# Residual stored inside the expert loop and a DRAM to DRAM adding transfer at the end, with 112 patch rows and routing by quarters

**Trace summary.** The page is one execution under the profiler, slowest core; times in us unless marked ns, Lnnn a source line. Parts: engine busy times, 40 slices in busy tenths (PEclk is TensorE's granted clock), DMA queues, the critical chain, the costliest instruction groups (busy, mean ns, idle before and its releaser), DMA issues.

```text
span 604.0 us, 12268 instructions
## 1 busy us (share of the span) xinstructions
PE 523.8 (87%) x4042; PEld 432.0 (72%) x4043; DVE 355.2 (59%) x1105; ACT 297.1 (49%) x724; POOL 154.0 (25%) x125
## 2 busy tenths in 40 slices
PE   1997878998988899999997969999999999999930
PEld 1997854544545677777664759999999999999930
DVE  0954984667565777777549824544574454455423
ACT  0006204565756555555430117676766767667610
POOL 0000222112110000000000033565556556556430
PEclk9999687999999999999997979999999999999985
DMA  8775000000000000000494011223223322322229
GB/s 222 275 241 189 0 1 1 0 1 2 1 1 1 2 22 21 22 22 21 152 426 163 0 34 21 46 40 44 48 40 42 46 46 39 46 43 41 35 26 290
DMA packets 29978, 40.95 MB, mean 68 GB/s; under 512 B 6002, under 2 KB 25752, under 8 KB 29484
## 3 DMA queue, kind: packets, MB, share of 16 engines
q1 hardware_dynamic: 17224, 26.54, 12.7%
q0 software_dynamic: 9216, 9.44, 10.7%
q10 hardware_dynamic: 3498, 4.46, 2.6%
HBM read 28.55 MB, written 11.87 MB: 67 GB/s over the span
## 4 chain that ended last, share of the span: by engine, by line
PE 65%; DVE 12%; DMA 12%; issue 4%; ACT 4%; SPq 1%; DVEq 0%; POOLq 0%; ACTq 0%
PE bank L1126 16%; DMA arena<-in_xwin_dram 7%; PE bank L741 5%; PE scores_ps L1100 5%; PE bank L1100 5%; PE bank L836 3%; PE scores_ps L1104 3%; PE bank L1104 3%; DMA planes<-place_a,place_c 3%; PE scores_ps L914 2%; DVE arena L1328 2%; PE bank L974 2%; PE bank L1081 2%; DVE rows L1175 2%; DVE arena L1250 2%
## 5 line engine op out<-in xcount | busy, mean ns | idle before, releaser
L1126 PE MATMUL bank<-arena,vx 128*128 x576 | 106.2, 335 | 0.0
L428 POOL DMA_INDIRECT planes<-place_a,place_c x48 | 78.0, 1624 | 92.7 <-ACT place_a L720 70.8
L1126 PEld LDWEIGHTS bank<-arena,vx 128*128 128x128 f32 x576 | 92.3, 190 | 5.7
L690 ACT ACTIVATE arena<-arena 128x1158 f32 x48 | 56.0, 1169 | 62.2 <-ACT vx L702 35.0
L415 POOL DMA_INDIRECT rows<-x_rows,place_c x48 | 47.6, 992 | 101.6 <-DVE place_c L1559 87.2
L1732 DVE TENSOR_TENSOR place_a<-bank,place_a 128x192 f32<-128x192 f32 x48 | 17.1, 357 | 79.2 <-PE bank L1126 64.8
L702 ACT ACTIVATE vx<-scores_ps,arena 128x128 f32<-128x128 f32 x144 | 39.7, 375 | 24.3 <-PE scores_ps L1104 24.3
L702 ACT ACTIVATE vx<-bank,arena 128x128 f32<-128x128 f32 x144 | 39.7, 374 | 15.1 <-PE bank L1104 15.1
L741 PE MATMUL bank<-cst,ones 128*128 128x384 f32 x106 | 40.0, 517 | 0.0
L1328 DVE TENSOR_TENSOR arena<-scores_ps,cst 128x876 f32<-128x876 f32 x32 | 34.1, 1066 | 6.9 <-PE scores_ps L917 6.6
L1100 PE MATMUL scores_ps<-vx,arena 128*128 128x128 f32 x288 | 37.3, 281 | 0.0
(11 more groups left out here) (300 smaller groups left out, 1083.7 us busy)
## 6 DMA issues: line engine op xcount, KB each, us to landing
arena<-in_w_dram SPq DMA_DIRECT2D x1, 4632.0 KB, 21.8
arena<-in_w_dram SPq DMA_DIRECT2D x1, 4608.0 KB, 14.8
arena<-in_xwin_dram SPq DMA_DIRECT2D x2, 1944.0 KB
arena<-in_wpatch_dram SPq DMA_DIRECT2D x5, 729.0 KB
planes<-zero SPq DMA_DIRECT2D x1, 2688.0 KB, 10.9
x_rows<-rows SPq DMA_DIRECT2D x8, 288.0 KB, 3.1
arena<-planes SPq DMA_DIRECT2D x4, 576.0 KB, 6.3
cst<-in_consts_dram ACTq DMA_DIRECT2D x1, 1050.0 KB, 13.2
```

Source lines behind the costliest of these rows:

```text
L428: pool.indirect_dma_start(out=planes, out_offset=bass.IndirectOffsetOnAxis(ap=to_row[:, t:t + 1].bitcast(U32), axis=0), in_=y2[:, t % 4, : ...
L690: A.activation(w1s[:, w, :], w1[:, ds(e * W1C, W1C)], ACT.Copy).then_inc(s["w1_copied"], 1)
L1126: last = nc.tensor.matmul(bank[5 + w][:, 0:D], hT[:, w, 128 * c:128 * (c + 1)], w2[:, c, ds(e0 * D, D)], start=c == 0, stop=c == FC - 1)
```

**Old kernel.**

- time, median of 3: 606.32 us (602.55 to 608.26)
- profiled execution, its own time: 606.06 us
- span of the profile: 604.0 us
- busy: PE, PEld, DVE, ACT, POOL: 87%, 72%, 59%, 49%, 25%
- mean granted TensorE clock: 0.952
- loads, 15 to 20 us: DMA share, rate: 0.80, 281 GB/s
- loads, 30 to 35 us: DMA share, rate: 0.88, 296 GB/s
- loads, 35 to 40 us: DMA share, rate: 0.78, 216 GB/s
- w1 and w2 loads, 300 to 320 us: DMA share, rate: 0.99, 423 GB/s
- stretch 356 to 360 us: granted clock: 0.50
- period of a tile in the loop, by the chain of waits: 4.57 us

**Reference program.**

```python
tokens = _patchify(_shifted_concat(x), 16)            # 5 shifts of 3 channels, 16 x 16 patches: 3840 values
normed = _layernorm(tokens, gamma, beta)
h = jnp.einsum('bnd,de->bne', normed, W) + b          # 16 x 36 x 192
h = jnp.concatenate([h, _L0_txt_ref(x_txt, ...)], axis=1)   # 16 x 164 x 192
h = h + _L0_attn_ref(_layernorm(h), ...)
x = _layernorm(h)
# feed-forward part
v = jnp.clip(x @ v_w + v_b, -3, 3)
G = bk_green_diag(-2.0 + v - 1j)                      # two recurrences along the 164 tokens
feats = jnp.stack([G.real, G.imag], axis=-1)
probs = softmax(x @ gate_w + gate_b)                  # 8 experts
topv, topi = top_k(probs, 2)                          # the two weights sum to 1
y_e = gelu(x @ w1[e] + b1[e]) @ w2[e] + b2[e]         # 192 -> 768 -> 192
h = h + sum_of_two(topv * y_topi) + bk_scale * (clip(feats, -10, 10) @ out_w + out_b)
```

**Modification.** The patch arrays are padded from 108 to 112 rows. ScalarE squares the windows in two halves, each when its own load has landed, with four buffers; VectorE folds by halves too. The token one-hots move behind the second weight shift on VectorE. GpSimd's two memsets of spare rows of `qk` move ahead of the attention set-up, and a Tanh of one column is issued early on ScalarE. In routing, `where`, `carry` and `pick` are made by quarters, the list matmuls move ahead of the `v` matmuls, 24 filler matmuls become 14 and 4, the gather indices are made straight from PSUM, and some VectorE operations change order. Rows of `x2_rows` and of the plane are laid out as in the output, so that the two have the same order. The spectral term is added two slots a tile in tiles 24 to 35, `h` is stored to the output in the loop after that, and after the last scatter one GpSimd transfer adds the plane to the output from DRAM to DRAM.

```diff
-KP = 2 * CH * WIN
+KR = 2 * CH * WIN
+KP = -(-KR // 16) * 16
...
+FEATURES = 24
...
-    x2_rows = nc.dram_tensor("x2_rows", (PLANE, D), F, kind="Internal").ap()
-    planes = nc.dram_tensor("planes", (PLANE + 4 * 128, D), F, kind="Internal").ap()
+    x2_rows = nc.dram_tensor("x2_rows", (B * L, D), F, kind="Internal").ap()
+    planes = nc.dram_tensor("planes", (PLANE + 128, D), F, kind="Internal").ap()
...
-        xsq = p0[0:KP, 0:2 * PT].rearrange("p (u n) -> p u n", u=2)
+        xsq = p0[0:KP, 0:2 * PT].rearrange("p (u n) -> p u n", u=4)
...
+            x2d = x2_rows.rearrange("(b l) n -> b l n", l=L)
 
             def store_rows(i):
                 sp.wait_ge(s["x2_ready"], 3 * (i + 1))
-                sp.dma_start(x2d[:, 3 * i:3 * i + 3, :], x2[:, i % 2]).then_inc(s[f"x2_stored{i % 2}"], 16)
+                sp.dma_start(x2d[2 * i:2 * i + 2, NI:L].rearrange("b p n -> p b n"), x2[:, i % 2, 0:2]).then_inc(s[f"x2_stored{i % 2}"], 16)
+                for b in range(2):
+                    sp.dma_start(x2d[2 * i + b, 0:NI], x2[64 * b:64 * b + NI, i % 2, 2]).then_inc(s[f"x2_stored{i % 2}"], 16)
...
-            sp.wait_ge(s["w1_copied"], TILES)
-            for j in range(4):
-                sp.wait_ge(s[f"plane_written{j}"], 4 * TILES)
-            pd = planes[0:PLANE].rearrange("(s p) n -> p s n", p=128)
-            for c in range(PARTS):
-                sp.dma_start(plane_in[:, PER * c:PER * (c + 1), :], pd[:, PER * c:PER * (c + 1), :]).then_inc(s[f"plane_in{c}"], 16)
-
+            sp.wait_ge(s["features_added"], 1)
             od = out.rearrange("(i b) l n -> b l i n", b=2)
             hv = h[:, :, :].rearrange("p (i j) n -> p j i n", j=3)
-            for c in range(PARTS):
-                sp.wait_ge(s["total_ready"], c + 1)
-                at = slice(PER // 3 * c, PER // 3 * (c + 1))
-                sp.dma_start(od[0, NI:L, at], hv[:, 0, at]).then_inc(s["out_written"], 16)
-                sp.dma_start(od[0, 0:NI, at], hv[0:NI, 2, at]).then_inc(s["out_written"], 16)
-            sp.wait_ge(s["out_written"], 64 * PARTS)
+            for b in range(2):
+                sp.dma_start(od[b, NI:L], hv[:, b]).then_inc(s["base_written"], 16)
+                sp.dma_start(od[b, 0:NI], hv[64 * b:64 * b + NI, 2]).then_inc(s["base_written"], 16)
+            sp.wait_ge(s["base_written"], 64)
...
+            pool.wait_ge(s["zero_ready"], 1)
+            pool.wait_ge(s["beta_sums"], 1)
+            pool.wait_ge(s["weff_ready"], 1)
+            P.memset(qk[64:128, 1, :], 0.0).then_inc(s["spare_cleared"], 1)
+            pool.wait_ge(s["spare_cleared"], 1)
+            P.memset(qk[64:128, 3, :], 0.0).then_inc(s["spare_cleared"], 1)
+            pool.wait_ge(s["spare_cleared"], 2)
+            pool.wait_ge(s["squares_folded"], 2 * (NK - 1))
             pool.wait_ge(s["square_sums"], 1)
...
-            pool.wait_ge(s["weff_ready"], 1)
-            P.memset(qk[64:128, 1, :], 0.0).then_inc(s["spare_cleared"], 1)
-            pool.wait_ge(s["spare_cleared"], 1)
-            P.memset(qk[64:128, 3, :], 0.0).then_inc(s["spare_cleared"], 1)
-            pool.wait_ge(s["spare_cleared"], 2)
...
+                if t == 0:
+                    pool.wait_ge(s["targets_ready"], 1)
...
+            pool.wait_ge(s["base_written"], 64)
+            for j in range(4):
+                pool.wait_ge(s[f"plane_written{j}"], 4 * TILES)
+            pool.dma_start(out.rearrange("b l n -> (b l) n"), planes[0:B * L], accum_op=ALU.add,
+                           max_dma_last_dim=8 * D * 4).then_inc(s["out_written"], 16)
+            pool.wait_ge(s["out_written"], 16)
...
-            for k in range(NK):
-                if k >= 3:
-                    act.wait_ge(s["squares_folded"], k - 2)
-                nc.scalar.activation(xsq[:, k % 2, :] if k else xss, xwin[:, k, :], ACT.Square,
-                                     scale=C("root", KP)[:, k:k + 1]).then_inc(s["squares_ready"], 1)
+                half = slice(PT // 2 * n, PT // 2 * (n + 1))
+                for k in range(NK):
+                    c = (NK - 1) * n + k - 1
+                    if k and c >= 4:
+                        act.wait_ge(s["squares_folded"], c - 3)
+                    nc.scalar.activation(xsq[:, c % 4, :] if k else xss[:, half], xwin[:, k, half], ACT.Square,
+                                         scale=C("root", KP)[:, k:k + 1]).then_inc(s["squares_ready"], 1)
...
+            nc.scalar.activation(vtok[:, 0:1], eps_t[:, :], ACT.Tanh)
...
+            keep_clock(bank[3], 14)
+            per = 2 * SLOTS // CUTS
+            for n in range(2 * SLOTS):
+                if n % per == 0:
+                    pe.wait_ge(s["pick_ready"], n // per + 1)
+                last = nc.tensor.matmul(bank[6][:, 0:2 * TILES], pick[:, n, :], carry[:, n].rearrange("p c t -> p (c t)"),
+                                        start=n == 0, stop=n == 2 * SLOTS - 1)
+            last.then_inc(s["lists_psum"], 1)
...
+            keep_clock(bank[3], 4)
...
-            keep_clock(bank[3], 24)
-            per = 2 * SLOTS // CUTS
-            pe.wait_ge(s["carry_ready"], 1)
...
+            def token_choices():
+                dve.wait_ge(s["constants_in"], 16)
+                dve.wait_ge(s["tokens_in"], 16)
+
+                ch.done(V.tensor_scalar(tokneg, tok_i, 0, 64.0, ALU.is_lt, ALU.mult))
+                ch.sync()
+                ch.done(V.tensor_tensor(tok_f, tokneg, tok_i, ALU.add))
+                ch.sync()
+                V.tensor_scalar(tok_f, tok_f, 69.0, C("tok", 70), ALU.min, ALU.is_equal).then_inc(s["onehot_ready"], 1)
+                V.tensor_copy(weff[:, :, D], C("mult", KP))
...
+                if q == 2:
+                    token_choices()
...
-            for k in range(1, NK):
-                dve.wait_ge(s["squares_ready"], k + 1)
-                if k >= 2:
-                    dve.wait_ge(s["squares_folded"], k - 1)
-                V.tensor_tensor(xss, xss, xsq[:, k % 2, :], ALU.add).then_inc(s["squares_folded"], 1)
+            for n in range(2):
+                half = slice(PT // 2 * n, PT // 2 * (n + 1))
+                for k in range(1, NK):
+                    dve.wait_ge(s["squares_ready"], NK * n + k + 1)
+                    if k >= 2:
+                        dve.wait_ge(s["squares_folded"], (NK - 1) * n + k - 1)
+                    V.tensor_tensor(xss[:, half], xss[:, half], xsq[:, ((NK - 1) * n + k - 1) % 4, :], ALU.add).then_inc(s["squares_folded"], 1)
...
+            for w in range(2):
+                dve.wait_ge(s[f"x2_stored{w}"], 24 * PAIRS)
+            per = 2 * SLOTS // CUTS
+            weight = wk[:, :, :].rearrange("p k s -> p (k s)")
+            for n in range(CUTS):
+                at = slice(per * n, per * (n + 1))
+                V.tensor_tensor(where[:, at, :], lohi_f[:, 1, at].unsqueeze(2).to_broadcast([128, per, TILES]),
+                                C("steps").unsqueeze(1).to_broadcast([128, per, TILES]), ALU.is_equal).then_inc(s["where_ready"], 1)
+                dve.wait_ge(s["where_ready"], n + 1)
+                V.tensor_tensor(carry[:, at, 0, :], where[:, at, :], C("code")[:, at].unsqueeze(2).to_broadcast([128, per, TILES]), ALU.mult)
+                V.tensor_tensor(carry[:, at, 1, :], where[:, at, :], weight[:, at].unsqueeze(2).to_broadcast([128, per, TILES]), ALU.mult)
+                V.tensor_tensor(pick[:, at, :], lohi_f[:, 0, at].unsqueeze(2).to_broadcast([128, per, 128]),
+                                C("iota128").unsqueeze(1).to_broadcast([128, per, 128]), ALU.is_equal).then_inc(s["pick_ready"], 1)
...
-            ch.done(V.tensor_tensor(where[:, :, :], lohi_f[:, 1, :].unsqueeze(2).to_broadcast([128, 2 * SLOTS, TILES]),
-                                    C("steps").unsqueeze(1).to_broadcast([128, 2 * SLOTS, TILES]), ALU.is_equal))
-            ch.sync()
-            V.tensor_tensor(carry[:, :, 0, :], where[:, :, :], C("code").unsqueeze(2).to_broadcast([128, 2 * SLOTS, TILES]), ALU.mult)
-            V.tensor_tensor(carry[:, :, 1, :], where[:, :, :],
-                            wk[:, :, :].rearrange("p k s -> p (k s)").unsqueeze(2).to_broadcast([128, 2 * SLOTS, TILES]),
-                            ALU.mult).then_inc(s["carry_ready"], 1)
-            per = 2 * SLOTS // CUTS
-            for n in range(CUTS):
-                V.tensor_tensor(pick[:, per * n:per * (n + 1), :], lohi_f[:, 0, per * n:per * (n + 1)].unsqueeze(2).to_broadcast([128, per, 128]),
-                                C("iota128").unsqueeze(1).to_broadcast([128, per, 128]), ALU.is_equal).then_inc(s["pick_ready"], 1)
...
             dve.wait_ge(s["lists_psum"], 1)
+            V.tensor_scalar(from_row[:, :], bank[6][:, 0:TILES], -1.0, 0.0, ALU.add, ALU.max).then_inc(s["lists_ready"], 1)
             ch.done(V.tensor_copy(lists[:, 0:2, :], bank[6][:, 0:2 * TILES].rearrange("p (c t) -> p c t", c=2)))
             ch.sync()
```

(88 more changed lines are left out.)

2 lines of the change are left out of this document (removed).

**Forecast.** The expert loop was taken as bound by TensorE at 4.57 us per tile, its matmuls kept. Gains of 15 us (start), 7.5 (routing) and 1.5 (tail), less 0 to 1 for the store, gave 583 us, range 573 to 593.

**Outcome.** The edit saved 2.9% of the run time.

| | before | after |
|---|---|---|
| time, median | 605.94 us (602.55 to 608.26, 4 runs) | 587.93 us (587.58 to 588.49, 4 runs) |
| ratio, 95% interval | | 0.9708 (0.9661 to 0.9755) |
| span of the profile | 604.0 us | 586.1 us |
| mean granted TensorE clock | 0.952 | 0.965 |

The kernel before spreads much more than the one after: in the comparisons further down its medians of 13 runs were 602.41 and 602.03 us, with single runs from 595.9 to 605.7 us. So the gain, 18 us here, is nearer 14 us against those runs. The profiled execution of the kernel before took 606.06 us and is one of its longest, so the leads in the next table are at the upper end; the runs further down, which put one part back into the kernel after, do not depend on it.

A forecast was written before the change was run, and what follows sets the result against it.

The forecast's parts named there:

- 15 us from the start: Start of the kernel: earlier square sums with the higher clock behind them, 11 us, plus moved memsets, about 4 us.
- Loads with 112 rows: Patch and window loads: 112 rows divide by 16 engines, 108 seemed to use 12; last windows some 8 us earlier.
- The 423 GB/s that the forecast compared with: Rate of the w1 and w2 loads at 0.99 busy, set against 281 GB/s at about 0.8 for patch weights and windows.
- Folding by halves, square sums near 55 us and 10 us earlier: Start: VectorE folds from about 38 to 49 us, TensorE reaches square sums near 55, ending about 10 us earlier.
- The forecast's one more microsecond: Start, behind the square sums: the higher clock makes the gain of about 10 us one of 11.
- Moved memsets, 4 us: GpSimd's two memsets, moved away from VectorE's first normalizations (two of 2.4 us, a later one 0.33), give back about 4 us.
- Routing, 7.5 us: List matmuls by quarters, only 2.7 us left behind the last selection: lists about 6.7 us sooner, gather indices 0.7 more.
- The end, 1.5 us gained: Tail of 15.9 us becomes one adding DRAM transfer of 2.0 MB, about 14 us with issue and landing.
- The residual's store in the loop, 0 to 1 us: Expert loop: storing the residual there should cost 0 to 1 us.
- The strongest way to end slower: Tail: adding transfer at the row scatters' pace, some 68 us for 2.0 MB, about 635 us in all; chance of slower 0.03.

**Why the prediction was right, and which of its steps were not.**

The forecast was 583 us (573 to 593), with 15 us from the start, 7.5 from routing, 1.5 from the end and up to 1 lost in the loop. Measured were 587.93 us against 605.94, a ratio of 0.9708 (0.9661 to 0.9755). The time lay inside the range, but two of the steps missed: the loads and the end. The start came out at 14.3 us by attention's first product and routing at 6.8; the end lost 3.4 us instead of gaining 1.5, and that is most of the 5 us between forecast and measurement.

**Main cause.** The start of the kernel gave most: attention's first product moved from 92.0 to 77.7 us. Squaring and folding the windows by halves is the largest single part. With that alone put back to full width the kernel took 595.18 us, 7.3 more, VectorE's folding ended at 61.1 us instead of 53.9, TensorE stood idle 4.9 us ahead of the square sums, and the first gather of the expert loop came 8.8 us later (340.2 against 331.3 us).

With GpSimd's two memsets alone put back behind the attention set-up the first gather came 4.9 us later and the time was 2.5 us longer; with routing's old order alone put back it came 4.7 us later and the time was 7.4 us longer (595.29 us). The positions of the first gather are the better measure, as the unchanged loop behind it varied between 233.8 and 237.1 us. If they add up, they are 18.4 us of the 22.5 us by which the first gather moved against the kernel before; what the other 4 us are, no run separates, though earlier windows (about 2 us) and a higher granted clock in the fillers of routing (1.5 us) are seen in the traces.

The new end costs time: with the old end, the old layouts of rows and plane, and no store in the loop, the kernel took 582.57 us, 5.4 less.

**Loads with 112 rows, said to bring the windows 8 us earlier.** This step missed. The last windows came 2.3 us earlier (squaring could start at 46.2 us against 48.5), and nothing of that can be put down to the rows: with 108 rows again, all else as after, it started at 46.7 us and the time was 588.04 us, and with 112 rows and the squares at full width the windows were there at 47.0 us. What brought the 2 us is open. The reading of the DMA share was right as far as it went. It was 0.80 with 108 rows and 1.02 with 112, as if 12 of 16 engines had been in use, and then all. The error was to take the share for the limit: the rate was 280 GB/s at a share of 0.80 and 289 at 1.02, so what bounds these loads isn't the number of engines; what it is instead, no run shows. The 423 GB/s that the forecast compared with belong to other loads (w1 and w2). The Trainium skill, "DMA: Bandwidth & Descriptors", section "Why a DMA increments its semaphore by 16 and not by 1", states that a transfer is spread over the largest number of engines up to 16 that divides the slowest dimension of both sides, which makes 12 for 108 and 16 for 112. By that rule the trace agrees in the share.

**Folding by halves, square sums near 55 us and 10 us earlier.** Right in size, though folding ended at 53.9 us and not at 49, as the windows came late. TensorE's six patch groups ran from 37.8 to 55.5 us; the square sums began at 55.5 and ended 9.4 us earlier (57.4 against 66.8). But in both kernels what the next step waited for was VectorE and not the sums: VectorE takes its statistics behind the folding and reads the sums some 5.3 us after the folding ends, at 68.4 us before and 59.15 after, when they have been there for 1.6 to 1.8 us. Folding that ended at 49 us would have moved that reading to the sums' end at 57.4 at best. So the 4.9 us that the late windows cost in the folding were worth only 1.8 us, which the forecast had not worked out; that part is luck. The forecast's one more microsecond, for the higher clock behind the sums, came as well: before, the last 18 patch matmuls took 8.5 us, TensorE ran late, and VectorE waited 1.25 us for it ahead of the first normalization; after, they took 6.15 us, VectorE did not wait, and the first normalization started 10.7 us earlier.

**Moved memsets, 4 us.** Right in mechanism, and nearly in size. From the first normalization to attention's first product the lead grew by 3.6 us. With the memsets put back beside them, two pairs of normalizations took about 2.0 and 2.4 us each instead of 0.34, exactly while the memsets ran (76.25 to 80.9 us), and the time was 590.44 us, 2.5 more. At their new place, from 32.8 us, they stand beside VectorE operations that read PSUM, and those kept their 0.5 us. The Trainium skill, "GPSIMD Engine Reference", section "Specifications", says that GpSimd's SBUF interfaces are shared with VectorE and contend with instructions in a two-port mode or with two SBUF inputs. The trace agrees for the normalizations, tensor_scalar operations on SBUF, which were slowed about sevenfold (2.38 against 0.33 us); which of the two conditions they met, no run separates.

**Attention** had no term in the forecast, and the lead grew by 1.4 us in it. Nearly all of that was there when GpSimd began to add the third pair of samples (94.86 against 110.55 us); the granted clock was 0.57 from 88 to 96 us and 0.78 from 100 to 108 us in the kernel before, and in the kernel after 0.62 from 76 to 80 us, 0.95 in the next 4 us and 1.00 from there to 108 us. No run isolates it.

**Routing, 7.5 us.** Right in mechanism. From the end of attention to the first gather it was 37.3 us and became 30.5, so 6.8 us. The last quarter's matmuls ended 3 us behind the last selection, where 2.7 had been expected and the kernel before had 8.5; the last selection itself came 0.7 us sooner, and the indices straight from PSUM took one operation of 0.22 us and saved 0.7. Not all of it is the new order, though. With the old order put back into the kernel after, alone, the stretch was 35.8 us and the matmuls ended 6.9 us behind the last selection, so the order is worth 5.3 us there. The other 1.5 us is the 24 fillers, 17.7 us long in the kernel before and 16.1 in that run, with a granted clock of 0.56 and 0.98 in the 4 us in which most of the difference arose. With the old order the list matmuls stood behind all the fillers and began at 323.4 us, about 1 us after the first quarter of the selections was there; with the new one they began as soon as it was, at 315.8 us.

**The end, 1.5 us gained.** This step missed, on the wrong side. The adding transfer was sized well: expected at about 14 us with issue and landing, it took 13.5 (566.9 to 580.4). What the sum left out is what comes behind it. GpSimd closes its program with a drain that ended 4.0 to 5.2 us after the last transfer it had issued was down: 5.2 us here and in the four other traces in which GpSimd itself waits for the adding transfer, and 4.0 us in the three in which it reaches the drain while its last transfer is still under way. In the kernel before, that transfer was the last scatter, and 12 us of plane reading and storing on other queues stood behind the drain, so it cost nothing. Making a GpSimd transfer the last work of the kernel puts the drain on the path. So the stretch behind the last scatter grew from 15.9 to 19.2 us. I first took the drain for something that starts after GpSimd's own wait, and had SyncE wait instead. The drain then began at the issue, lasted 16.9 us, ended at 585.7 us, 4.0 us behind the landing, and the time stayed at 587.72 us. It follows the transfer, whoever waits for it.

**The residual's store in the loop, 0 to 1 us.** Somewhat small. The stretch from the first gather to the last landing grew by 1.2 us against the kernel before, and beside the store one scatter was issued 7.35 us after the one ahead of it, where 4.5 is usual:

```profile
507.21 1.59 POOL L425 DMA_INDIRECT planes<-place_a,place_c  x1 [1.50 <-ACT place_a L727]
...
514.56 1.59 POOL L425 DMA_INDIRECT planes<-place_a,place_c  x1 [4.46 <-DMA planes<-place_a,place_c]
```

With the old end, and so without the store and with the spectral term at its old place and pace, that stretch was 233.0 us against 235.5, 2.5 us less. In other kernels with the store it was between 233.8 and 237.1 us, and in the kernel before 234.3, so the price is not settled, nor is what share of it is the store and what the spectral term's two slots a tile. The store's four transfers are issued from 506.9 us on, where the long gap is.

**The strongest way to end slower**, that the adding transfer runs at the pace of the row scatters (98 KB in 3.34 us), did not come: 2.0 MB in 12.8 us, at 205 to 215 GB/s while it ran.

**What to carry to other kernels.**

A high share of DMA engines is not a high rate: before changing a layout to use more of them, compare the GB/s of two stretches. Where a wait for a whole load holds a long elementwise chain, cutting the chain at the boundary of the loads is worth about the part that then runs beside the second load: the folding of the first half took 6.3 us here, and the folding's end moved by 7.3. How much more an earlier end would give depends on the work that other engines have in front of the same step. When the last work of a kernel moves to a GpSimd transfer, add the 4 to 5 us that GpSimd's closing drain took here. With last transfers on the queues of SyncE and ScalarE, as in the old end, the drain was hidden; an adding transfer on another queue was not run. And where one part put back changes the time by a few us, read a position in the trace ahead of the stages that vary by themselves.

**What the runs showed of the hardware.**

- GpSimd's drain at the end of its program lasted until 4.0 us after its last transfer had landed where GpSimd reached it before the landing (three traces; 7.53, 7.59 and 16.92 us long, by how early), and was 5.05 us long, ending 5.2 us after the landing, where GpSimd had waited for it (five traces). SyncE's, in the same traces, took 0.007 us.
- An adding DRAM to DRAM transfer of 1968 KB kept all 16 DMA engines busy (share 1.05) at 205 to 215 GB/s and landed 12.8 us after its issue. Reading the plane back and storing the sum through SBUF ran at 325 to 368 GB/s both ways together, with a share of 1.10.
- The granted TensorE clock from 60 to 62 and from 62 to 64 us was 0.82 and 0.50 in the kernel before, where TensorE had been idle from 57.3 to 63.3 us, and 1.00 in the kernel after, where it had not been: with part of them at the lower level the last 18 patch matmuls took 8.5 us, all at the higher 6.15.
